# A graph layer with linear attention and routed tokens on one core: layer-norm arithmetic moved between engines, search counts reduced elsewhere, the routed stage reordered

## The edit

Layer norms 1 and 2: VectorE does (x - mean) * gain and then times the power plus the bias row (or the sum kept in gxb), each as one scalar_tensor_tensor; GpSimd keeps the powers, gxb, x1b, and base. The bias of the attention output is added by GpSimd to all 20 blocks ahead of the loop. The first search keeps 737 tokens and the second 512, so that the last chunk's short half is no longer at the very end. A digit's counts are summed over blocks by a tensor_reduce on VectorE and over partitions by one float32 product; before, 16 or 20 accumulating float16 products did both. The transposed tokens have two buffers, and the routed stage's instructions stand in another order; the last chunk's two halves are finished one after the other.

```diff
-FIRST = 3 * 2 * P
-SURE = 2 * (FIRST // (2 * P))
+SURE = 6
+REST = 2 * NS - SURE
+FIRST = KEEP - REST * P
...
-        x2t, at = over(e_m, 0, [P, DK, 2 * P])
+        x2t, at = over(e_m, 0, [P, 2, DK * 2 * P])
+        x2t = x2t.rearrange("p u (k q) -> p u k q", k=DK)
... GpSimd, norm_tail
-                if st.real():
-
-                    pool.wait_ge(s["x16"], NT)
-                    pool.wait_ge(s["xT"], NT)
-                    pool.wait_ge(s["kvm"], 1)
-                    xt = xn[:, bass.ds(st.i, 1), :].rearrange("p a f -> p (a f)")
-                    G.tensor_tensor(xt, xt, row["bo"], ALU.add).then_inc(s["xnb"], 1)
...
-                    pool.wait_ge(s["x1c"], t1.done())
-                    G.tensor_tensor(x1a[:, :], x1a[:, :], row["g1"], ALU.mult).then_inc(s["x1p"], 1)
-                    pool.wait_ge(s["x1p"], t1.done())
-                    wait(pool, s["T2"], t1.back(2).done())
-                    wait(pool, s["ve2"], t1.back(2).done())
-                    G.tensor_tensor(x1[:, t1.par, :], x1a[:, :], row["c1"], ALU.add).then_inc(s["x1"], 1)
...
-                if t2.real():
-                    pool.wait_ge(s["z1"], t2.done())
-                    G.tensor_tensor(z1[:, :], z1[:, :], row["g2"], ALU.mult).then_inc(s["x2c"], 1)
-                    pool.wait_ge(s["x2c"], t2.done())
-                    wait(pool, s["w"], t2.back(1).done())
-                    wait(pool, s["base"], t2.back(1).done())
-                    G.tensor_tensor(x2[:, :], z1[:, :], gxb[:, t2.par, :], ALU.add).then_inc(s["x2"], 1)
             pool.wait_ge(s["const"], NCONST)
+            pool.wait_ge(s["xT"], NT)
+            pool.wait_ge(s["x16"], NT)
+            with pool.Fori(0, NT) as t:
+                xt = xn[:, bass.ds(t, 1), :].rearrange("p a f -> p (a f)")
+                G.tensor_tensor(xt, xt, row["bo"], ALU.add).then_inc(s["xnb"], 1)
             steps(pool, NT + 3, norm_tail)
... VectorE, norm1 (norm2 in the same way, with g2 and gxb)
+                V.scalar_tensor_tensor(out=x1a[:, :], in0=r1[:, :], scalar=mvs[:, 0, 0:1], in1=row["g1"], op0=ALU.subtract,
+                                       op1=ALU.mult).then_inc(s["x1c"], 1)
+                dve.wait_ge(s["x1c"], t.done())
                 dve.wait_ge(s["r1"], t.done())
-                wait(dve, s["x1"], t.back(1).done())
-                V.tensor_scalar(x1a[:, :], r1[:, :], mvs[:, 0, 0:1], rs[:, 0:1], ALU.subtract, ALU.mult).then_inc(s["x1c"], 1)
+                wait(dve, s["T2"], t.back(2).done())
+                wait(dve, s["x1b"], t.back(2).done())
+                V.scalar_tensor_tensor(out=x1[:, t.par, :], in0=x1a[:, :], scalar=rs[:, 0:1], in1=row["c1"], op0=ALU.mult,
+                                       op1=ALU.add).then_inc(s["x1"], 1)
... VectorE, count_over
-                       op0=ALU.subtract, op1=ALU.is_ge).then_inc(s["cmp"], 1)
+                       op0=ALU.subtract, op1=ALU.is_ge).then_inc(s["over"], 1)
+                dve.wait_ge(s["over"], lot * ROUNDS + n + 1)
+                V.tensor_reduce(out=sums[:, :], in_=over_t[:, 0:c, :].rearrange("p c d -> p d c"),
+                                axis=mybir.AxisListType.X, op=ALU.add).then_inc(s["cmp"], 1)
... VectorE, mix: heads_and_mean(t1) behind next_digit(0, 1) and count_over(0, 2); slots(0) right behind totals(0)
... VectorE, behind the loop
             routing_weights(0)
             search_keys(1)
-            digits(1, 0, 6)
-            count_over(1, 6)
-            out_bias(0)
-            next_digit(1, 6)
+            digits(1, 0, 7)
             count_over(1, 7)
-            routed_out(0)
-            routing_weights(1)
+            out_bias(0, 0)
+            out_bias(0, 1)
             next_digit(1, 7)
             masks(1)
+            routed_out(0, 0)
+            routed_out(0, 1)
             totals(1)
             slots(1)
-            out_bias(1)
-            routed_out(1)
+            routing_weights(1)
             token_ids(1)
-            routing_weights(2)
-            for q in range(2, NS):
+            for q in range(1, NS):
... (the last chunk: bias and weighting of half 0, then of half 1)
... TensorE, count_over
-                for k in range(c):
-                    i = T.matmul(pC[:, 0:DIG], ones16[:, :], over_t[:, k, :], start=(k == 0), stop=(k == c - 1))
-                i.then_inc(s["cnt_t"], 1)
+                T.matmul(pC[:, 0:DIG], ones[:, :], sums[:, :], start=True, stop=True).then_inc(s["cnt_t"], 1)
... TensorE, mix: count_over(0, 2) halfway in to_hidden, and
                 if step == NT:
-                    count_over(0, 2)
                     count_over(0, 3)
+                if step == NT + 1:
+                    pick(0)
...
                     from_hidden(t2, 1)
                 if step == NT:
                     count_over(0, 7)
-                if step == NT + 1:
-                    pick(0)
... TensorE, behind the loop
+            def last_rows(u):
+
+                pe.wait_ge(s["gel"], NS * DUOS)
+                for m in range(HK):
+                    i = T.matmul(pR[u][:, 0:D], gt[:, (NS - 1) % 2, m, u * P:(u + 1) * P], f2[:, m, :], start=(m == 0),
+                                 stop=(m == HK - 1))
+                i.then_inc(s["F2"], DUOS // 2)
+
             gathered(0)
             for d in range(DUOS):
+                if d == DUOS - 1:
+                    gathered(1)
                 first_layer(0, d)
-            gathered(1)
... (counts, ranks_within, ranks_across and pick of the second search one piece earlier between the layer pieces)
-            for d in range(DUOS):
+            for d in range(DUOS - 1):
                 second_layer(2, d)
             gathered(3)
+            second_layer(2, DUOS - 1)
             for d in range(DUOS):
+                if d == DUOS - 1:
+                    gathered(4)
                 first_layer(3, d)
-            gathered(4)
             for d in range(DUOS):
                 first_layer(4, d)
                 second_layer(3, d)
-            for d in range(DUOS):
-                second_layer(4, d)
+            pe.wait_ge(s["yoc"], 2 * (NS - 1))
+            for u in range(2):
+                last_rows(u)
```

More of the change, by code:

```diff
@@ L148, in gps_layer @@
         dacc = sb("dacc", [P, NT])
-        e_m = sb("e", [P, (DK + 2 * HK) * 2 * P])
+        e_m = sb("e", [P, 2 * (DK + HK) * 2 * P])
         wo = sb("wo", [P, DK, D])
@@ L268, in gps_layer @@
         dig_j = sb("dig_j", [P, DIG])
-        ones16 = sb("ones16", [P, P], f16)
+        sums = sb("sums", [P, DIG])
         mk = sb("mk", [P, 2 * NT + 1])
@@ L307, in gps_layer @@
             qphi acc kvm cov flag etr tot blkc oh win Aev agg num att atc aggr T1 T1c OG
-            og ogc ve1 r1 x1c x1p x1 gxb T2 T2c W1 rel W2 y1 ln2c ve2 r2 z1 x2c x2 ve3 r3 ln3c
-            xn2 wsum w base keys cmp cnt_t digit mask tots totc pre slots ohb picked sids sidc wsc ybj T3 T3c F1 gel F2 yoc yo
+            og ogc ve1 r1 x1c x1 gxb T2 T2c W1 rel W2 y1 ln2c ve2 r2 z1 x2 ve3 r3 ln3c
+            xn2 wsum w base keys over cmp cnt_t digit mask tots totc pre slots ohb picked sids sidc wsc ybj T3 T3c F1 gel F2 yoc yo
             f_in scop rows2_in xnb x1b atm
@@ L329, in gps_layer @@
         dst_c = dst.rearrange("(n a) -> n a", a=1)
-        NCONST = 40
+        NCONST = 39
         VSET = 16
@@ L455, in _ @@
             link(G.memset(head_of[:, :], 0.0))
-            link(G.memset(ones16[:, :], 1.0))
             for d in range(4):
@@ L527, in scatter_rows @@
                 for c in range(2 * q, 2 * q + 2):
-                    r = min(P, KEEP - c * P)
+                    r = FIRST - c * P if c == SURE - 1 else P
                     pool.wait_ge(s["yo"], c + 1)
@@ L704, in gathered @@
                 act.wait_ge(s["T3"], q + 1)
-                A.activation(x2t[:, :, :].rearrange("p k q -> p (k q)"), pX[:, :], ACT.Copy).then_inc(s["T3c"], 1)
+                A.activation(x2t[:, q % 2, :, :].rearrange("p k q -> p (k q)"), pX[:, :], ACT.Copy).then_inc(s["T3c"], 1)
             def gelu(q, d):
@@ L940, in norm2 @@
             def norm2(t):
+                V.scalar_tensor_tensor(out=z1[:, :], in0=r2[:, :], scalar=mvs[:, 1, 0:1], in1=row["g2"], op0=ALU.subtract,
+                                       op1=ALU.mult).then_inc(s["z1"], 1)
+                dve.wait_ge(s["z1"], t.done())
                 dve.wait_ge(s["r2"], t.done())
-                wait(dve, s["x2"], t.back(1).done())
-                V.tensor_scalar(z1[:, :], r2[:, :], mvs[:, 1, 0:1], rs[:, 1:2], ALU.subtract, ALU.mult).then_inc(s["z1"], 1)
+                dve.wait_ge(s["gxb"], t.done())
+                wait(dve, s["base"], t.back(1).done())
+                V.scalar_tensor_tensor(out=x2[:, :], in0=z1[:, :], scalar=rs[:, 1:2], in1=gxb[:, t.par, :], op0=ALU.mult,
+                                       op1=ALU.add).then_inc(s["x2"], 1)
             def stats3(t):
@@ L1021, in slots @@
                 c, keep = (ET1, NT)[lot], (FIRST, KEEP - FIRST)[lot]
```

(88 more changed lines are left out.)

## What the kernel has to compute

```python
xn = layernorm(x)
aggr = segment_sum(xn[src], dst) / maximum(count, 1)
gnn = aggr @ W_l.T + xn @ W_r.T + b_r
att = phi(q) (sum phi(k) v) / (phi(q) . sum phi(k) + 1e-6) @ Wo + bo     # 8 heads, no mask
x1 = layernorm(xn + att, ln1_g, ln1_b)
x2 = layernorm(x1 + relu(x1 @ W1 + b1) @ W2 + b2, ln2_g, ln2_b)
x = x + gnn + x2
z = layernorm(x)
weights = z @ wr + br
sel = top_k(weights, 1250)[:1249]
y = (gelu(z[sel] @ w1 + b1) @ w2 + b2) * weights[sel]
return x + (z with y added at the rows sel)
```

## Baseline

| | us |
|---|---|
| time, median of 3 runs (lowest, highest) | 621.12 (619.91, 621.91) |
| profiled execution, its span | 620.09, 618.3 |
| PE busy | 544.6 (88%) |
| DVE busy | 449.8 (73%) |
| POOL busy | 272.5 (44%) |
| ACT busy | 215.8 (35%) |

### Its profile

One profiled execution on the slowest core, in us unless ns is written; L12 is line 12 of the kernel. 1 busy time (PEld: TensorE's weight loads), 2 busy tenths in 40 slices (PEclk: granted clock), 3 DMA queues, 4 the chain that ended last, 5 costly groups with the idle time before them and its releaser, 6 DMA issues.

```text
span 618.3 us, 13874 instructions
## 1 busy us (share of the span) xinstructions
PE 544.6 (88%) x4588; PEld 431.1 (70%) x4588; DVE 449.8 (73%) x1151; ACT 215.8 (35%) x630; POOL 272.5 (44%) x367
## 2 busy tenths in 40 slices
PE   1799985899999999999999999999999885999991
PEld 1467654577787768777787777877778674888781
DVE  4686577687899888989889888998889673244110
ACT  0457764333343234332343323433334201321310
POOL 2888880034435463454534455354543435111312
PEclk9899997799999999999999999999999987999996
DMA  8722243023110101101011010110110003100200
GB/s 248 243 80 77 77 150 105 28 59 114 43 52 31 48 27 51 51 25 51 25 51 51 25 50 26 51 51 25 35 55 28 19 9 94 56 18 23 81 17 15
DMA packets 29562, 36.60 MB, mean 59 GB/s; under 512 B 3480, under 2 KB 24805, under 8 KB 29402
## 3 DMA queue, kind: packets, MB, share of 16 engines
q1 hardware_dynamic: 26298, 29.90, 14.8%
q0 software_dynamic: 2128, 5.22, 2.7%
q10 hardware_dynamic: 1104, 1.06, 0.6%
HBM read 21.83 MB, written 14.32 MB: 58 GB/s over the span
## 4 chain that ended last, share of the span: by engine, by line
issue 30%; PE 24%; POOL 23%; DVE 13%; ACT 4%; DMA 3%; POOLq 1%; DVEq 1%; SPq 0%; ACTq 0%
PE bank L1442 6%; PE bank L1453 6%; DVE oh L878 4%; POOL xn L547 3%; POOL rs L570 3%; POOL rs L538 3%; POOL z L577 3%; PE bank L1407 2%; PE bank L1317 2%; POOL x L560 2%; POOL x1a L556 2%; DVE hid L803 2%; POOL gxb L554 2%; PE bank L1327 2%; POOL x1b L574 2%
## 5 line engine op out<-in xcount | busy, mean ns | idle before, releaser
L878 DVE TENSOR_TENSOR oh<-iota_n,blk 128x1024 f16<-128x1024 f16 x320 | 197.6, 674 | 2.3 <-ACT blk L648 1.3
L658 ACT ACTIVATE adj<-bank 128x320 f16<-128x320 f32 x160 | 64.1, 444 | 84.9 <-PE bank L1281 84.9
L1407 PE MATMUL bank<-xn,adj 128*128 128x512 f16 x400 | 91.8, 385 | 0.0
L1281 PE MATMUL bank<-oh 128*128 128x80 f16 x1280 | 64.8, 205 | 21.2 <-DVE oh L878 20.8
L1281 PEld LDWEIGHTS bank<-oh 128*128 128x128 f16 x1280 | 57.3, 101 | 32.1 <-DVE oh L878 21.1
L1317 PE MATMUL bank<-x1t,w 128*128 128x128 f32 x640 | 78.4, 282 | 0.5 <-ACT x1t L672 0.5
L1327 PE MATMUL bank<-w,hid 128*128 128x256 f32 x320 | 77.0, 384 | 0.0
L1317 PEld LDWEIGHTS bank<-x1t,w 128*128 128x128 f32 x640 | 74.6, 195 | 1.9 <-ACT x1t L672 0.7
L1407 PEld LDWEIGHTS bank<-xn,adj 128*128 128x128 f16 x400 | 39.6, 99 | 46.6 <-issue 2.6
L1327 PEld LDWEIGHTS bank<-w,hid 128*128 128x128 f32 x320 | 57.8, 190 | 6.2
L551 POOL TENSOR_TENSOR rs<-ves,minus_half 128x1 f32<-128x1 f32 x20 | 11.0, 550 | 108.7 <-DVE ves L909 108.7
(11 more groups left out here) (200 smaller groups left out, 954.8 us busy)
## 6 DMA issues: line engine op xcount, KB each, us to landing
xq_d<-hid SPq DMA_DIRECT2D x40, 128.0 KB, 1.7
io<-xq_d SPq DMA_DIRECT2D x40, 128.0 KB, 2.2
xb_d<-xb SPq DMA_DIRECT2D x20, 256.0 KB, 2.1
io<-in_x SPq DMA_DIRECT2D x19, 128.0 KB, 2.1
out<-xb SPq DMA_DIRECT2D x19, 128.0 KB, 1.9
w<-in_w SPq DMA_DIRECT2D x2, 1024.0 KB, 5.4
f<-in_f SPq DMA_DIRECT2D x2, 1024.0 KB, 8.2
xn<-in_x SPq DMA_DIRECT2D x3, 640.0 KB, 11.8
```

Source lines behind the costliest of these rows:

```text
L658: A.activation(adj[:, a.par, :, w * WPU * W:(w + 1) * WPU * W], pW[w % 2][:, 0:WPU * KEYS].rearrange("p (d c) -> p c d", c=NT), ACT.Copy). ...
L878: i = V.tensor_tensor(oh[:, w % OH, :, :].rearrange("p e (m r) -> p e m r", r=DUP), iota_n[:, 0:n].rearrange("p (m r) -> p m r", r=DUP).un ...
L1281: i = T.matmul(pW[w % 2][:, v * KEYS:(v + 1) * KEYS], oh_s[:, w % OH, e, :], oh_k[:, w % OH, e, :], start=(j == 0), stop=(j == TPW - 1))
L1407: i = T.matmul(pG[:, :], adj[:, a.par, c, :], xn16[:, c, :], start=(c == 0), stop=(c == NT - 1))
```

## Expected

VectorE was taken to set the loop's pace, with TensorE close behind. The loop's 13 us and 6.5 us from the other terms, net of 1.5 us taken back, made 19.5 us saved: 602 us, range 592 to 613.

## Measured

The kernel now needs 4.2% less time.

The changed kernel took 595.51 us, median of 4 runs (593.92 to 595.68), against 621.29 us before (median of 4 runs too): a ratio of 0.958, interval 0.956 to 0.961, 25.8 us less. The profiled execution took 595.68 us, its span is 593.9 us.

A forecast was written before the change was run, and what follows sets the result against it.

The forecast's parts named there:

- the sum: Whole kernel: 13 us from the loop plus 6.5 us from the other terms, 19.5 us saved.
- VectorE sets the pace, and TensorE's idle 1.0 us a step caps the gain: Node-block loop: VectorE saves 1.2 to 1.6 us a step, TensorE's idle caps it at 1.0; counted 0.75, 13 us.
- The norms on VectorE go from 2.3 us to four times 0.4 us: Loop step: 0.66 + 0.81 + 0.81 = 2.3 us become about four operations of 0.4 us, half the contended price.
- The strongest way to the other side: VectorE's two-input operations collide with GpSimd, 0.8 us each, +1 us a step; digits grow 0.5 us: 640 us; slower 0.04.
- four one-hots: Loop step: beside GpSimd's two 256-wide operations they take 3.15 us instead of 2.18; most of the extra 1.0 us goes.
- Behind the loop 6.5 us in all: First tokens 2 to 3 us, counts about 3, bubbles 2, split chunk 0.4, less 1.5 for the digit chain.
- split halves: Routed stage's last chunk: splitting it gives 0.4 us.
- Picking the first tokens ahead of the second-layer products: Behind the loop: picking no longer waits for 3.46 us of second-layer products, saving 2 to 3 us.
- The counts: Behind the loop: eight counts of 0.49 us on TensorE become one short product each, saving about 3 us.
- 1.5 us were allowed: End of the loop: the reductions lengthen VectorE's digit chain, so 1.5 us of the gain is taken back.
- TensorE's waits for ScalarE's copy of the gathered tokens: Behind the loop: three bubbles of some 0.65 us around ScalarE's 0.61 us copy close, saving 2 us.

## Review

### Why the prediction was right in the time and wrong in the sum

The kernel fell from 621.3 to 595.5 us, inside the predicted 592 to 613. The larger part, 15.9 us, came from the searches and the routed stage: with these changed and the loop left as it was, the kernel took 605.3 us. The largest piece there is the last scatter, which now carries 128 rows in place of 97 and ends 3.9 us after its issue in place of 10.3. The rest, some 10 us, is the loop's: its 19 steps take 19.9 us less, and it begins 9.8 us later. Most of both has one cause: VectorE's one-hots take longer while GpSimd adds rows beside them. Four additions a step put back on GpSimd, whose results nothing reads, made the steps 16.7 us longer and the kernel 17.9 us slower (613.4 us).

- **"VectorE sets the pace, and TensorE's idle 1.0 us a step caps the gain": right, and undersized.** I counted 0.75 us over 18 steps, 13 us. The step fell by 1.05 us, 19.9 us over 19 steps. The cap was reached: in a stretch of 120 us TensorE's idle time went from 6.5 to 0.1 us.
- **"The norms on VectorE go from 2.3 us to four times 0.4 us": this step failed.** They take 3.2 us. The first of each pair costs 0.48 us, but the wait for GpSimd's power only shrank from 0.66 to 0.49 us, as the power itself went from 0.55 to 0.72 us beside that first operation, and the second of each pair still runs beside an addition of GpSimd and takes 0.88 and 0.83 us. The strongest way to the other side had named that price, 0.8 us, and for the second of each pair it came. The gain came from elsewhere: four one-hots fell from 3.15 to 2.08 us, as the sum had it, and six more from 3.61 to 3.09 us because the addition of the attention bias left the step, which the sum had left out.
- **Not foreseen: the bias ahead of the loop holds up the loop's start.** The prediction put no price on the move. GpSimd's 20 additions, 19.7 us, run beside the first 22 one-hots, which TensorE needs for the first block: 20.2 us in place of 11.1. Of the 9.8 us by which the loop starts later, 8.0 are this. With the bias back in the loop the kernel took 594.05 us, so this part of the change gained nothing.
- **"Behind the loop 6.5 us in all": 14.3 us, and the term that failed is the end.** For the last chunk the sum had 0.4 us for its split halves. What counted was which scatter comes last: the 97 rows of the old split end 10.3 us after their issue, 128 rows 3.9 us after, 6.4 us less. With only the split 768 + 481 put back the kernel took 600.75 us, 5.2 us more. The other terms came near their size. Picking the first tokens ahead of the second-layer products, 2 to 3 us, gave about 3.3 us: so much shorter is the end of the loop with the counts done the old way on TensorE (36.5 us against 39.8). The counts, about 3 us claimed, gave some 2.0 us behind the loop and took 1.1 us back at its end, where 1.5 us were allowed; with the old counts the kernel took 596.55 us. TensorE's waits for ScalarE's copy of the gathered tokens fell from 2.7 to 0.7 us, the 2 us claimed. About 1 us of the routed stage's 12.1 us less (12.1 − 6.4 − 2.6 − 2.0) stays open: no run took it apart.

That the total came so near was luck in part, as the errors cancelled: some 7 us too little for the loop, some 8 us too little for the end, and 10 us of a start that the sum did not have. (By the traces that leaves 5 us; by the medians the kernel was 6 us better than predicted.)

Why one-hots and norms suffer and others do not: the Trainium skill, page "SBUF — State Buffer", section "Who interferes with whom", says that a VectorE instruction with two SBUF inputs contends with a GpSimd instruction that reads SBUF, and one with at most one SBUF input outside the two-port modes does not. The traces agree: beside the idle additions the one-hots, with two inputs in SBUF, went from 2.08 to 3.15 us, while an addition with one input from PSUM stayed at 0.42 us and a statistics instruction at 0.43 us.

On short packets the Trainium skill, page "DMA: Bandwidth & Descriptors", section "Specifications", gives 512 B as the least transfer for line rate. Here that is not what made the scatter of 97 rows slow, although 391 of its 416 packets are under 512 B: the rows went in 25 packets of 4 KB (the last of 1 KB), one behind another over 5.6 us, and most of the short ones had moved 3.5 us before the last of these. It took 8.8 us to land, 128 rows 2.4 us.

### What to carry to other kernels

Price work that moves off GpSimd, or to another time on it, by what VectorE does beside it: the 20 additions of the bias cost 8.0 us ahead of the loop and 8.3 us in its steps, some 0.4 us each in either place, so moving them won nothing. GpSimd stood idle for the 9.6 us just before, where the code has it wait for the edge search's flag; no run tried them there. To test for contention, add work that nothing waits for and see which instructions stretch. At a kernel's end look at what follows the last product: here the scatter of 97 rows belonged in the middle, where its slow landing is hidden.

### What the runs showed of the hardware

- The scatter of 97 rows was cut into 416 packets, that of 128 rows into 48. The 25 packets with the 97 rows went one behind another over 5.6 us; the 32 with the 128 rows all started within 0.35 us. In the middle of the changed kernel, where nothing waited for it, the scatter of 97 rows still landed after 8.3 us.
- A VectorE scalar_tensor_tensor over 256 float32, two inputs in SBUF, took 0.48 us with GpSimd idle, and 0.83 to 0.88 us where an addition on GpSimd was already running. Where it started just ahead of GpSimd's instruction it kept 0.48 us and GpSimd's stretched: the power from 0.55 to 0.72 us, the addition x1b from 0.72 to 1.00 us.
- The reduction of 128x320 float16 counts to 128x16 took 0.73 us on VectorE, against 0.49 us of TensorE's time for the 20 products that it replaced.
